# A transformer stack on one core: the order of stack loads and row maxima on the DMA queue of the attention

## The chip, the cores and the metric

The kernel runs on one core of a Trainium2 chip. The metric is the device time of one execution in microseconds. A core has five engines with instruction streams of their own (PE is TensorE, DVE is VectorE, ACT is ScalarE, POOL is GpSimd, SP is SyncE), which meet only at semaphores. Here SP computes nothing: its stream is one long list of DMA issues with waits between them.

## What is computed

Input `x` is 4 batches of 512 tokens with 288 channels, `cond` 4 x 288. Three transformer layers and a rotation follow each other. Each layer has the same attention, with 16 heads of 18 channels:

```python
mod = silu(c) @ w_adaln + b_adaln            # shift, scale, gate, twice
h = _modulate(_ln(x), sh_msa, sc_msa)
qkv = (h @ w_qkv + b_qkv).reshape(B, N, 3, nh, hd).transpose(2, 0, 3, 1, 4)
q, k, v = (qkv[0], qkv[1], qkv[2])
attn = softmax(einsum('bhqd,bhkd->bhqk', q, k) * hd ** (-0.5), axis=-1)
o = einsum('bhqk,bhkd->bhqd', attn, v).transpose(0, 2, 1, 3).reshape(B, N, C)
x = x + g_msa[:, None, :] * (o @ w_proj + b_proj)
```

Layer 0 goes on with a mixture of four experts (top 2 by a gate), layers 1 and 2 with a GELU block of width 1152. At the end each batch is rotated in a 64-dimensional subspace (a QR, a matrix exponential).

## The kernel before

**Precision and parts.** Products are made from float32r parts: each factor is split into a high and a low part. For the attention, `qkv(l, b)` makes the queries and keys of batch b in five chunks (m = 0 to 4, QN = 5). ACT copies a chunk from PSUM (L1310), DVE makes its low part (L2188, semaphore `s_r1`), and SP stores both to DRAM (L828, `qk_parts_d`, semaphores `s_pd`, one for each m). The chunk buffers are used again by the next batch.

**Rounds.** The attention of a layer is 16 rounds i (4 batches x 4 groups g of four heads, `b, g = divmod(i, HG)`). The scores of round i need two things in the tiles `q_stack` and `k_stack` of group g = i % 4:

- The stacks: `load_stacks(i)` gathers the parts of the group's heads from DRAM with eight DMAs (L808 to L811, four of 144 KB and four of 72 KB).
- A row with the negated maximum of each query's scores, so that the exponential stays in range: `place_max(i)` writes it with four small DMAs (L856), from the tile `minus_max_t`.

The maxima are made two rounds ahead. PE computes the scores of round i + 2 in PSUM once (`scores(l, i + 2, u)`, eight steps u, L1547), DVE reduces each to a maximum (`row_max`, L2196) and turns all of a round (`turn_max`, L2201, semaphore `s_mc`), SP places them, and PE computes the scores of the round again, transposed and less the maximum (`scores_t`, 16 steps, L1571, semaphore `s_st`). ACT takes the exponential (L1341) and PE multiplies it with the values (`use_probs`, L1580). PE's order in round i is, for u = 0 to 7: `scores_t(i, 2u)`, `scores(i + 2, u)`, `scores_t(i, 2u + 1)`, and at some u a `use_probs`. The first `scores(i + 2, 0)` waits for the stacks of round i + 2, the first `scores_t(i, 0)` for the maximum of round i. So the stacks of i + 3 are first read in round i + 1.

**SP's order.** SP stores the parts of all batches in order. After the store (b, m) = (2, 0) it waits until the region of the stacks is free and loads stacks 0. After (3, 0) come `load_ones` (a row of ones in `k_stack`) and stacks 1; after the last store stacks 2, `place_max(0)` and stacks 3. Then follows the loop over rounds: wait until the scores of round i - 1 are done (`s_st` of 256 l + 16 i), `load_stacks(i + 3)` (into the tiles that round i - 1 has left), `place_max(i + 1)`. `parts_stored(B - 1)`, the wait for the stores of the last batch, stands in round 1. In round 12, after its `place_max(13)`, come `ffn_loads`: in layers 0 and 1 the stores of the next layer's gates, and in all layers the weights of the block behind the attention, 2.6 MB. `place_max(14)` and `place_max(15)` follow on the same queue.

**Start of the attention.** While PE makes `qkv(l, 3)`, it already computes the scores of round 0 for its maximum, then those of round 1, and then begins round 0.

**End of the attention.** In rounds 14 and 15 no scores two rounds ahead are left. PE turns the outputs of batch 0 (L1620, at the start of round 14) and the normalised rows (L1493) in between.

Of the kernel before, what the change touches and what calls it, by code (L numbers as in the profile page):

```python
# [15 lines left out]
B, N, C = 4, 512, 288  # L16
# [12 lines left out]
HG = HEADS // 4  # L29
QKC = 2 * C  # L30
QN = (QKC + P - 1) // P
# [47 lines left out]
def build(nc, x, cond, layers, l3_P, l3_W, l3_b, out):  # L79
    ctx = ExitStack()  # L80
    with ctx:
# [199 lines left out]
        def sem(name):  # L281
            return ctx.enter_context(nc.semaphore(name))
# [38 lines left out]
        s_st = sem("scores_t")  # L321
# [88 lines left out]
        def tn(l, s, b):  # L410
            if l == 0:
                return b if s == 0 else B + b
            return 2 * B + 12 * (l - 1) + (b if s == 0 else 3 + s + 2 * b)
# [50 lines left out]
        def chunk(m):  # L464
            return min(P, QKC - P * m)

        def part(i):
            return PT[0:chunk(i % QN), i % QN]
# [13 lines left out]
        def parts_in(l, b):  # L482
            return 16 * (B * l + b + 1)
# [28 lines left out]
        def first_set(l):  # L512
            return l - 1

        def sets_of(l):
            return [f for f, (a, _) in enumerate(SETS) if a == l]
# [84 lines left out]
        def _(sp):  # L601
            x_v = x.rearrange("b (t p) c -> b p t c", p=P)

            def load_k288(dst, w, bias, s):

                sp.dma_start(dst[:, 0:KC, :], w[0:KC * P, :].rearrange("(k p) n -> p k n", p=P)).then_inc(s, 16)
                for r in range(3):
                    sp.dma_start(dst[r * TAIL:(r + 1) * TAIL, KC, :], w[KC * P:C, :]).then_inc(s, 16)
                for r in range(2):
                    sp.dma_start(dst[T3 + r:T3 + r + 1, KC, :], bias.unsqueeze(0)).then_inc(s, 16)  # L610

            def load_ada(l, h):

                cols, s = slice(3 * C * h, 3 * C * (h + 1)), (s_ra, s_rb)[h]
                dst = ada(l)[h]
                sp.dma_start(dst[0:96, :, :], layers[l]["ada_w"][:, cols].rearrange("(k p) n -> p k n", p=96)).then_inc(s, 16)
                sp.dma_start(dst[96:97, 0, :], layers[l]["ada_b"][cols].unsqueeze(0)).then_inc(s, 16)
# [7 lines left out]
            def load_w1(f):  # L625
                w1, b1, _, _ = ffn_weights(f)
                load_k288(RAW1, w1, b1, s_ra)
# [32 lines left out]
            def load_gate(l, g):  # L660
                sp.wait_ge(s_gd, mods_stored(l))
                sp.dma_start((GMSA, GMLP)[g][:, :, :], GD[l][2 + 3 * g].partition_broadcast(P)).then_inc((s_gm, s_gl)[g], 16)
# [134 lines left out]
            for l in range(LAYERS):  # L797
                if l + 1 < LAYERS:
                    sp.wait_ge(s_wl, split_no["q", l, 3 * (KC + 1) - 1] + 1)
                    load_ada(l + 1, 0)  # L800
                def load_stacks(i):

                    b, g = divmod(i, HG)
                    for hf in range(2):
                        q, k = [QKD[l][:, b, C * w + 4 * HD * g:C * w + 4 * HD * (g + 1), :].rearrange("a (d f h) t -> f a d (h t)", f=2, h=2)[hf] for w in range(2)]
                        twice, once = slice(HALF * hf, HALF * hf + 2 * HD), slice(HALF * hf + 2 * HD, HALF * hf + STK)
                        Qg, Kg = [T[:, g].bitcast(F32).rearrange("p h t -> p (h t)") for T in (Q6, K6)]
                        sp.dma_start(Qg[twice], q[0:1].to_broadcast([2, HD, 2 * N]).rearrange("a d n -> d a n")).then_inc(s_ld[g], 16)  # L808
                        sp.dma_start(Kg[twice], k.rearrange("a d n -> d a n")).then_inc(s_ld[g], 16)
                        sp.dma_start(Qg[once], q[1]).then_inc(s_ld[g], 16)  # L810
                        sp.dma_start(Kg[once], k[0]).then_inc(s_ld[g], 16)  # L811

                def parts_stored(b):
                    for i in range(PARTS):
                        sp.wait_ge(s_pd[i], parts_in(l, b))


                def load_ones():

                    for hf in range(2):  # L820
                        row = slice(HALF * hf + STK, HALF * hf + STK + 1)
                        sp.dma_start(K6[row].bitcast(F32).rearrange("o g h n -> o (g h n)"), ONED).then_inc(s_or, 16)

                for b in range(B):
                    for m in range(QN):
                        i = QN * (B * l + b) + m
                        sp.wait_ge(s_r1, i + 1)
                        sp.dma_start(QKD[l][:, b, P * m:P * m + chunk(m), :].rearrange("a p t -> p a t"),  # L828
                                     part(i).bitcast(F32)).then_inc(s_pd[m], 16)
                        if (b, m) == (2, 0):  # L830
                            sp.wait_ge(s_one, 16)
                            sp.wait_ge(s_tr, 3 * tn(l, 1, 0))
                            sp.wait_ge(s_lo, tn(l, 1, 0))
                            parts_stored(0)
                            load_stacks(0)
                        if (b, m) == (3, 0):
                            load_ones()
                            load_stacks(1)
                    if l == 0 and b == 2:
                        sp.wait_ge(s_wl, split_no["p", 0] + 1)  # L840
                        load_ada(1, 1)
                    if l >= 1 and b == 0:
                        sp.wait_ge(*((s_cb, 2 * B) if l == 1 else (s_xr, NT * (sets_of(l - 1)[-1] + 1))))
                        load_gate(l, 1)
                    if l == 0 and b == 0:
                        sp.wait_ge(s_mod, 1)
                        load_k288(RAWP, layers[0]["out_w"], layers[0]["out_b"], s_rb)
                        store_gates(0)

                def place_max(i):  # L850

                    g = i % HG
                    sp.wait_ge(s_mc, 16 * l + i + 1)
                    row = Q6[STK:HALF + STK + 1:HALF, g].bitcast(F32).rearrange("f h t -> f (h t)").rearrange("f (r k p) -> f r k p", k=4, p=32)
                    for k in range(4):
                        sp.dma_start(row[:, :, k, :], MXT[32 * k:32 * k + 16, g % 2, :]).then_inc(s_mr[g % 2], 16)  # L856

                load_stacks(2)
                place_max(0)
                load_stacks(3)  # L860
                if l == 0:
                    load_gate(0, 0)
                    load_gate(0, 1)
                f0 = first_set(l)

                def ffn_loads():
                    if l + 1 < LAYERS:
                        store_gates(l + 1)
                        sp.wait_ge(s_mod, l + 2)
                    else:  # L870
                        sp.wait_ge(s_wl, split_no["p", l] + 1)
                    load_w1(f0)
                    if l + 1 < LAYERS:
                        sp.wait_ge(s_gd, mods_stored(l + 1))
                    load_w2(f0)

                for i in range(B * HG):
                    if i == 1:
                        parts_stored(B - 1)
                    if 1 <= i and i + 3 < B * HG:  # L880
                        sp.wait_ge(s_st, 256 * l + 16 * i)
                        load_stacks(i + 3)
                    if i + 1 < B * HG:
                        place_max(i + 1)
                    if i == B * HG - HG:
                        ffn_loads()
                if l == 0:
                    load_mlp_cols()
                if l + 1 < LAYERS:
                    load_mods(l + 1)  # L890
                if l == 0:
                    moe_loads()

                for f in sets_of(l):
                    if l + 1 < LAYERS:
                        sp.wait_ge(s_wl, split_done("1", f, HM - 1))
                        load_k288(RAWQ, layers[l + 1]["qkv_w"], layers[l + 1]["qkv_b"], s_ra)
                        sp.wait_ge(s_wl, split_done("2", f, HM - 1))
                        load_k288(RAWP, layers[l + 1]["out_w"], layers[l + 1]["out_b"], s_rb)
                        sp.wait_ge(s_xa, NT * (l + 1))  # L900
                        load_gate(l + 1, 0)
                if l + 2 < LAYERS:
                    sp.wait_ge(s_wl, split_no["p", l + 1] + 1)
                    load_ada(l + 2, 1)
# [2028 lines left out]
```

## Time and profile before

| | us |
|---|---|
| median of 3 runs | 1626.18 |
| lowest, highest | 1621.65, 1626.41 |
| the profiled execution | 1626.41 |
| its span | 1624.6 |
| PE busy in it | 1468.2 |
| DVE, ACT, POOL busy | 1200.0, 935.8, 742.6 |

The profile is of one execution. "Busy" is the time in which an engine has an instruction running. Times in the views are microseconds from the start of the span. The attention of layer 0 lies at about 113 to 274 us, that of layer 1 at 825 to 990 and that of layer 2 at 1249 to 1410.

### The profile page before, as it was taken

How to read it: one execution, taken by the hardware profiler on the slowest of the kernel's cores; microseconds unless marked ns; L12 is line 12 of the kernel's file. 1: busy time of each engine (PE TensorE's matmuls, PEld its weight loads, DVE VectorE, ACT ScalarE, POOL GpSimd, SP SyncE). 2: the span in 40 equal slices, each digit the busy share in tenths (PEclk: the TensorE clock that was granted, in tenths of full speed). 3: DMA queues.
4: the chain of work that ended last, by engine and by line, in shares of the span. 5: the costliest groups of instructions: out<-in, count | busy, mean ns of one | idle time of the engine just before them, and what ended most of it. 6: DMA issues, size and time to landing. Idle time of an engine off the chain costs nothing.

```text
span 1624.6 us, 26535 instructions
## 1 busy us (share of the span) xinstructions
PE 1468.2 (90%) x8965; PEld 1004.3 (62%) x8965; DVE 1200.0 (74%) x2217; ACT 935.8 (58%) x1690; POOL 742.6 (46%) x1651
## 2 busy tenths in 40 slices
PE   5989999887899998896789998899898999989998
PEld 4743334666799987785533334788784333468885
DVE  7578997756688777657589995677867999775653
ACT  3437886442566654565368886444643888764442
POOL 0556640255364553016656657666765666520000
PEclk9989999989999999999889999999998999999999
DMA  6574334025955554425743351211056333300001
GB/s 176 146 227 100 88 88 95 16 45 95 245 145 144 151 149 116 129 78 182 221 102 88 89 147 5 46 5 19 4 158 188 92 89 89 93 1 1 1 0 59
DMA packets 103331, 158.90 MB, mean 98 GB/s; under 512 B 34836, under 2 KB 69382, under 8 KB 103064
## 3 DMA queue, kind: packets, MB, share of 16 engines
q1 hardware_dynamic: 96668, 142.35, 29.7%
q0 software_dynamic: 6528, 14.85, 8.1%
q8 instruction: 72, 1.18, 0.3%
q14 instruction: 63, 0.52, 0.1%
HBM read 113.45 MB, written 39.10 MB: 94 GB/s over the span
## 4 chain that ended last, share of the span: by engine, by line
PE 63%; DVE 17%; DMA 5%; issue 4%; SPq 4%; ACT 4%; POOL 2%; another core or an unknown queue 0%; DVEq 0%; ACTq 0%; POOLq 0%
PE psum L1436 18%; PE psum L1571 12%; PE psum L1580 10%; PE psum L1738 6%; PE psum L1547 5%; PE psum L1875 5%; DVE minus_max L2196 2%; PE psum L1493 2%; DVE bn L2118 1%; POOL slot_tokens_d L1026 1%; DMA raw_a<-in_L_cond_b 1%; DVE x_norm L2140 1%; PE psum L1620 1%; DMA q_stack<-minus_max_t 1%; DVE hid_lo L2625 1%
## 5 line engine op out<-in xcount | busy, mean ns | idle before, releaser
L2196 DVE TENSOR_REDUCE minus_max<-psum 128x2 fp32r<-128x1024 f32 x384 | 452.2, 1220 | 48.9 <-PE psum L1547 48.6
L1341 ACT ACTIVATE probs<-psum 128x512 f32<-128x512 f32 x768 | 403.9, 605 | 127.3 <-PE psum L1571 126.9
L1571 PE MATMUL psum<-q_stack,k_stack 55*128 55x512 f32 x768 | 280.4, 465 | 8.6 <-ACT probs L1341 6.2
L1571 PEld LDWEIGHTS psum<-q_stack,k_stack 55*128 55x128 f32 x768 | 128.9, 192 | 245.5 <-ACT probs L1341 188.6
L1547 PE MATMUL psum<-k_stack,q_stack 54*128 54x512 f32 x768 | 234.4, 471 | 23.2 <-DVE minus_max L2196 17.7
L1436 PE MATMUL psum<-x_split,w_hi 128*128 128x512 f32 (+1 forms) x684 | 243.5, 399 | 13.0 <-DVE x_tail L2157 4.6
L952 POOL TENSOR_TENSOR qr_m<-qr_m 64x8 f32<-64x8 f32 (+35 forms) x544 | 191.9, 353 | 42.6
L1580 PE MATMUL psum<-probs,o_t 128*19 128x512 f32 x1536 | 204.5, 605 | 3.7
L947 POOL TENSOR_TENSOR qr_m<-qr_rows 64x288 f32<-64x288 f32 (+31 forms) x64 | 47.0, 735 | 248.1 <-DMA qr_rows<-qr_rows 248.1
L1436 PEld LDWEIGHTS psum<-x_split,w_hi 128*128 128x128 f32 x684 | 129.3, 191 | 38.3 <-issue 10.8
L1436 PE MATMUL psum<-x_split,w_lo 128*128 128x512 f32 (+1 forms) x342 | 131.9, 386 | 0.0
L1547 PEld LDWEIGHTS psum<-k_stack,q_stack 54*128 54x128 f32 x768 | 99.3, 194 | 52.5 <-DVE minus_max L2196 35.9
L1390 ACT ACTIVATE hid_f<-psum 128x512 f32<-128x512 f32 x72 | 42.9, 596 | 134.9 <-PE psum L1436 133.3
L1738 PE MATMUL psum<-w_hi,hid_hi 128*128 128x288 f32 x360 | 107.6, 299 | 4.4 <-DVE hid_lo L2478 4.1
L1249 ACT ACTIVATE hid_f<-psum 128x512 f32<-128x512 f32 (+1 forms) x99 | 55.2, 558 | 96.2 <-PE psum L1436 89.4
L2478 DVE TENSOR_TENSOR hid_lo<-hid_f,hid_hi 128x512 fp32r<-128x512 f32 (+1 forms) x99 | 66.6, 673 | 56.1 <-ACT hid_hi L1201 54.7
L1738 PE MATMUL psum<-w_hi,hid_lo 128*128 128x288 f32 x360 | 107.0, 297 | 0.0
L1436 PE MATMUL psum<-x_split,wqkv_hi 128*128 128x512 f32 (+1 forms) x240 | 91.7, 423 | 16.9 <-DVE qk_parts L2188 10.5
L1738 PE MATMUL psum<-w_lo,hid_hi 128*128 128x288 f32 x360 | 106.9, 297 | 0.0
L1039 POOL DMA_INDIRECT tile_rows<-moe_rows_d,tile_tokens x40 | 44.0, 1099 | 109.1 <-DMA tile_tokens<-slot_tokens_d 99.6
L2625 DVE TENSOR_TENSOR hid_lo<-hid_f,hid_hi 128x512 fp32r<-128x512 f32 x72 | 51.6, 717 | 52.8 <-ACT hid_hi L1216 52.2
L1875 PE MATMUL psum<-w_hi,hid_hi 128*128 128x288 f32 x288 | 87.3, 303 | 2.1 <-issue 1.2
(402 smaller groups left out, 3178.2 us busy)
## 6 DMA issues: line engine op xcount, KB each, us to landing
qk_parts_d<-qk_parts SPq DMA_DIRECT2D x48, 512.0 KB, 6.2
q_stack<-qk_parts_d SPq DMA_DIRECT2D x96, 144.0 KB
k_stack<-qk_parts_d SPq DMA_DIRECT2D x96, 144.0 KB
raw_b<-in_L_cond_w SPq DMA_DIRECT2D x30, 432.0 KB, 4.1
raw_a<-in_L_cond_w SPq DMA_DIRECT2D x30, 384.0 KB
q_stack<-qk_parts_d SPq DMA_DIRECT2D x96, 72.0 KB
k_stack<-qk_parts_d SPq DMA_DIRECT2D x96, 72.0 KB
moe_out_d<-branch SPq DMA_DIRECT2D x9, 576.0 KB, 3.1
```

Source lines behind the costliest of these rows:

```text
L952: step(gp.tensor_tensor(QM1[:, :, 0:h], QM1[:, :, 0:h], QM1[:, :, n - h:n], ALU.add))
L1249: act.activation(HF[:, j % 2, 0:width(t)], psum[:, j % 2, 0:width(t)], ACT.Gelu_apprx_tanh).then_inc(m_g, 1)
L1341: act.activation(PE_[:, v // 4, 2 * hf + pr, :], psum[:, score_bank(16 * i + v), :], ACT.Exp, scale=SCALE).then_inc(s_e, 1)
L1436: i = pe.matmul(dst, a, r, start=(n == 0), stop=(n == len(terms) - 1))
L1547: mm = pe.matmul(psum[:, bank + hf, :], Q6[half(hf, STK), g, pr, P * qt:P * qt + P], K6[half(hf, STK), g, pr, :], start=True, stop=True)
L1571: pe.matmul(psum[:, score_bank(n), :], K6[rows, g, pr, P * kt:P * kt + P], Q6[rows, g, pr, :], start=True, stop=True).then_inc(s_st, 1)
L1580: mm = pe.matmul(psum[32 * h:32 * h + VW, 6, :], values_of(b, kt)[:, g, h, 0:VW], PE_[:, kt, h, :], start=(kt == 0), stop=(kt == TT - 1))
L1738: mm = pe.matmul(psum[:, 4 + q, 0:C], h[:, m % 3, c], w[:, m, :], start=(m == 0 and n == 0), stop=(m == HM - 1 and n == 2))
L1875: mm = pe.matmul(psum[:, 4 + t, 0:C], h[:, m % 3, c], w[:, m, :], start=(m == 0 and n == 0), stop=(m == HM - 1 and n == 2))
L2196: dve.tensor_reduce(MX[:, i % 2, u:u + 9:8], psum[:, o:o + 2, :], AX.X, ALU.max, negate=True).then_inc(s_mx, 1)
L2478: dve.tensor_tensor(HL[:, m % 3, 0:w], HF[:, j % 2, 0:w], HH[:, m % 3, 0:w].bitcast(F32), ALU.subtract).then_inc(m_h, 1)
L2625: dve.tensor_tensor(HL[:, m % 3, :], HF[:, i % 2, :], HH[:, m % 3, :].bitcast(F32), ALU.subtract).then_inc(s_h, 1)
```

## The change

Only SP's stream is changed, in four ways, the same in each layer:

- `load_stacks(1)` comes right after the last store of batch 2, `load_ones` and `load_stacks(2)` after the store (3, 1).
- The wait for the stores of the last batch comes ahead of `place_max(0)`.
- In the loop over rounds `place_max(i + 1)` comes ahead of `load_stacks(i + 3)`.
- `load_stacks(i + 3)` waits for one more score, the first of round i.

```diff
@@ -833,9 +833,11 @@
                             parts_stored(0)
                             load_stacks(0)
-                        if (b, m) == (3, 0):
+                        if (b, m) == (2, QN - 1):
+                            load_stacks(1)
+                        if (b, m) == (3, 1):
                             load_ones()
-                            load_stacks(1)
+                            load_stacks(2)
@@ -855,7 +857,7 @@
-                load_stacks(2)
+                parts_stored(B - 1)
                 place_max(0)
                 load_stacks(3)
@@ -875,13 +877,11 @@
                 for i in range(B * HG):
-                    if i == 1:
-                        parts_stored(B - 1)
-                    if 1 <= i and i + 3 < B * HG:
-                        sp.wait_ge(s_st, 256 * l + 16 * i)
-                        load_stacks(i + 3)
                     if i + 1 < B * HG:
                         place_max(i + 1)
+                    if 1 <= i and i + 3 < B * HG:
+                        sp.wait_ge(s_st, 256 * l + 16 * i + 1)
+                        load_stacks(i + 3)
                     if i == B * HG - HG:
                         ffn_loads()
```

## Rows read from the trace of the kernel before

**Rows 1.** The page, busy time of each engine.

```profile
PE 1468.2 (90%) x8965; PEld 1004.3 (62%) x8965; DVE 1200.0 (74%) x2217; ACT 935.8 (58%) x1690; POOL 742.6 (46%) x1651
```

**Rows 2.** Who waited for the placed maxima (minus_max_t): us in total, times.

```profile
  PE psum L1571: 2.4, 3
```

**Rows 3.** Timeline of PE, one steady round: start, us, engine, line, operation, count.

```profile
188.44 0.73 PE L1547 MATMUL psum<-k_stack,q_stack 54*128 54x512 f32 x2
...
198.95 0.73 PE L1547 MATMUL psum<-k_stack,q_stack 54*128 54x512 f32 x2
```

**Rows 4.** Timeline of DVE, the turns of the maxima: layer 0.

```profile
104.16 0.21 DVE L2201 STREAM_TRANSPOSE minus_max_t<-minus_max 128x32 f32<-128x32 f32 x1
...
189.00 0.21 DVE L2201 STREAM_TRANSPOSE minus_max_t<-minus_max 128x32 f32<-128x32 f32 x1
...
199.52 0.21 DVE L2201 STREAM_TRANSPOSE minus_max_t<-minus_max 128x32 f32<-128x32 f32 x1
```

**Rows 5.** Timeline of SP's DMA issues, all layers.

```profile
97.39 5.13 SPq L828 DMA_DIRECT2D qk_parts_d<-qk_parts  x4
...
109.18 2.29 SPq L856 DMA_DIRECT2D q_stack<-minus_max_t  x4
...
187.55 0.83 SPq L808 DMA_DIRECT2D q_stack<-qk_parts_d  x1
...
192.62 2.26 SPq L856 DMA_DIRECT2D q_stack<-minus_max_t  x4
...
788.82 0.91 SPq L808 DMA_DIRECT2D q_stack<-qk_parts_d  x1
...
1242.38 2.32 SPq L856 DMA_DIRECT2D q_stack<-minus_max_t  x4
...
1281.49 0.82 SPq L808 DMA_DIRECT2D q_stack<-qk_parts_d  x1
...
1286.20 0.31 SPq L811 DMA_DIRECT2D k_stack<-qk_parts_d  x1
```

**Rows 6.** DMA view of 1281 to 1286.5, and of the last stores in layer 2.

```profile
DMA packets 157, 0.47 MB, mean 85 GB/s; under 512 B 46, under 2 KB 46, under 8 KB 156
...
q_stack<-qk_parts_d SPq DMA_DIRECT2D x2, 144.0 KB
...
qk_parts_d<-qk_parts SPq DMA_DIRECT2D x1, 256.0 KB, 6.1
```

**Rows 7.** Windows: length, busy us (instructions) of each engine, PEclk, DMA share, GB/s.

```profile
975.00:975.50 0.50, 0.04 (x4) 0.00 (x0) 0.50 (x1) 0.00 (x0) 0.50 (x2) 1.00 0.08 15
...
977.00:980.50 3.50, 3.50 (x18) 3.17 (x17) 0.05 (x1) 1.00 (x2) 2.77 (x11) 0.52 0.28 4
...
1286.20:1288.50 2.30, 2.30 (x16) 0.95 (x16) 2.07 (x3) 1.78 (x4) 1.81 (x8) 1.00 0.56 173
...
1289.00:1289.50 0.50, 0.41 (x5) 0.17 (x8) 0.50 (x2) 0.50 (x2) 0.42 (x2) 1.00 0.17 39
```

**Rows 8.** The chain that ended last: start us, us from issue to landing.

```profile
110.98 2.29 DMA q_stack<-minus_max_t
...
968.90 7.44 DMA q_stack<-minus_max_t
```

**Rows 9.** Timeline of PE at the ends; in brackets idle before, and what ended it.

```profile
262.79 0.49 PE L1571 MATMUL psum<-q_stack,k_stack 55*128 55x512 f32 x2 [0.53 <-DMA q_stack<-minus_max_t]
263.21 1.97 PE L1620 MATMUL psum<-ident,o_t 128*128 128x128 f32 x16
...
798.20 0.80 PE L1547 MATMUL psum<-k_stack,q_stack 54*128 54x512 f32 x2 [4.42 <-issue]
...
976.38 0.51 PE L1571 MATMUL psum<-q_stack,k_stack 55*128 55x512 f32 x2 [1.34 <-DMA q_stack<-minus_max_t]
976.82 3.59 PE L1620 MATMUL psum<-ident,o_t 128*128 128x128 f32 x16
...
1248.72 0.63 PE L1571 MATMUL psum<-q_stack,k_stack 55*128 55x512 f32 x1
```

## The prediction

> **What bounds the kernel now.** I read the page first, then who waits for the row maxima, then one steady attention round on SP, PE and DVE, the DMA traffic of such a round, and last the two ends of each layer's attention. The page says PE: busy 1468.2 of 1624.6 us [rows 1]. The change touches only the order of DMA issues on SP's queue, so the question is what PE loses there to late transfers. It is little: PE stood 2.4 us in all, three times, for a placed maximum [rows 2]: at the start of layer 0 and in round 14 of layers 0 and 1. That is nearly the whole prize of the change.
>
> A steady round takes 10.51 us: TensorE starts L1547, the first products of the maxima two rounds on, at 188.44 and at 198.95 [rows 3]. In it SP issues eight stack DMAs from 187.55 on and four maximum DMAs from 192.62 to 194.88 [rows 5]: 5.07 and 2.26 us. Both are used at the next round's start, near 198.9. So the stacks have 6.3 us after their last issue and the maxima 4.0. Neither is waited for in a steady round.
>
> **The rounds.** The change puts `place_max(i + 1)` ahead of `load_stacks(i + 3)`. DVE turns that maximum at 189.00 to 189.21 and the next at 199.52 to 199.73 [rows 4]. The second is the maximum whose products began at 188.44, so a turn is ready 11.29 us after its first product. SP started the stacks at 187.55, when the scores ended; now it waits for the turn, issues the four small DMAs (2.26 and two gaps of 0.04: 2.35 with the rest) and only then the stacks. The new wait for the first score of round i ends sooner than that and costs nothing. So the stack DMAs start 11.29 + 2.35 = 13.64 us after L1547 of round i began, and their data must be there when L1547 of round i + 2 begins, 21.02 us after it. Cover left, from the first issue to the last landing: 7.4 us. If it fails, PE waits in order with the rest of its round behind it, and ACT and DVE wait for PE.
>
> How long does it take? Stack DMAs were issued from 1281.49, the last at 1286.20 (4.71 after the first) [rows 5]. At 1286.5 only 0.47 MB of all traffic had moved, while eight DMAs are 4 x 144 + 4 x 72 KB = 864 KB, 0.885 MB [rows 6]. The rest went at 173 GB/s until 1288.5 and had faded to 39 GB/s by 1289.0 [rows 7]: the bytes end near 1289.0, 7.5 after the first issue. The landing comes later than the bytes: in layer 1 traffic was down to 15 GB/s at 975.0 to 975.5, and the landing released PE at 976.38 [rows 7, 9], so about 0.8 later. That makes 8.3. The small maximum DMAs no longer run among the last stack bytes, so I take 8.1. Below, the bound is 4.71 + 2.3 = 7.0 (2.29 is a maximum DMA's time from its last issue to landing [rows 8]), which costs nothing. Above, stack 0 of layer 1, issued from 788.82 with stores right behind it, released PE at 798.20 [rows 5, 9]: 9.4.
>
> With 8.1 the transfer is 0.7 us late. The loop goes over two rounds (maximum of round i, stacks, round i + 2), so a layer loses 0.7 us per two rounds. Twelve rounds of a layer wait for such a load: 6 x 0.7 = 4.2 us, and three layers **12.6 us** (0 at 7.4 or less, 18 x 2.0 = 36 at 9.4).
>
> The Trainium skill, "DMA: Bandwidth & Descriptors", section "Anatomy of one DMA", puts one DMA at about 2.0 us and its bytes at 436 GB/s. By that the last 72 KB would be there 4.71 + 2.2 = 6.9 us after the first issue, inside the cover, and this term would be 0. The trace speaks against using it here, since about half the bytes still stood in the queue at the last issue [rows 6].
>
> **The end of the attention.** In round 14 of layers 0 and 1 the chain runs through SP: `place_max(14)` is issued behind `ffn_loads` and lands as late as 7.44 us after its last issue [rows 8], since 2.6 MB of weights are ahead of it. PE stood 0.53 us in layer 0 and 1.34 us in layer 1 for it [rows 9]. SP's block of a round now starts at the turn, 189.25 instead of 187.55, so in round 12 `ffn_loads` and with them this landing come 1.7 us later. Where the rounds are already 0.7 late, 0.7 of it is counted: 1.0 each, **2.0 us**. In layer 2 no gate stores are ahead of the weights and PE did not wait at all: 0 (1.7 if that slack is gone).
>
> After the 1.34 us in layer 1 the granted clock was 0.52 from 977.0 to 980.5, so mostly 1.2 GHz [rows 7]; the 16 turns behind it (L1620) then took 3.59 us, against 1.97 in layer 0, where PE had stood only 0.53 us [rows 9]. Layer 0 would now stand about 1.5 us, and I expect it to pay the same difference: **1.6 us** (0 if the clock stays).
>
> **The start.** `load_stacks(1)` and `load_stacks(2)` go ahead of stores of the last batch, and `place_max(0)` now waits until all those stores have landed. In layer 0 it was issued at 109.18, behind stacks 2, though its maximum was ready at 104.37 [rows 4, 5]. It landed at 113.3 and released PE, which had stood 0.5 us [rows 2, 8]: a gain here is bounded by 0.5. Now the same issues stand ahead of it, with three stores as the last of them, so the last store is issued at 109.1 at the latest. But of the 5.13 us of the four stores at 97.39 [rows 5] most is SP held up by a full queue (one store takes 0.45 where nothing holds it); with such stalls gone I get 104.2. With the 6.1 us of the last store in layer 2 [rows 6] it lands at 110.3; I add 0.7 for the stacks just ahead: 111.0, which is 1.8 later than 109.18, and `place_max(1)` behind it has as little slack. **1.8 us** (0.5 to 3.8). In layer 2 PE starts its scores only at 1248.72, behind DVE's maxima, and `place_max(0)` was issued at 1242.38 [rows 5, 9]; issued at 1244 it ends at 1246.3 and lands by 1248: 0, at most 1 each for layers 1 and 2. Nobody waited for stacks 1 and 2, so their earlier issue brings nothing, and `load_ones` is needed only at the first score.
>
> **Sum.** 12.6 + 2.0 + 1.6 + 1.8 = 18.0 us. The profiled execution took 1626.41 us (span 1624.6 and 1.8 around it); the median of the three is 1626.18, 0.2 lower. 1626.4 + 18.0 = 1644.
>
> **Rivals.** *Stacks land in time* (7.4 us or less, where the page's arithmetic ends too): the rounds cost nothing, the end 2 x 1.7 = 3.4, the clock 1.6, the start 1.8: 6.8 us, 1633; with the clock kept and the short start 0.5 + 3.4, 1630. For it: the threshold is only 0.7 under my value. Against: the bytes left at the last issue.
> *Nothing shows*: stacks in time, the start hidden, and of the 3.4 at the end half is taken up, since in round 14 PE has ACT and DVE to wait for afterwards: 1628.
> *Stacks much later*: 8.8 us, nearer to the 9.4 with other traffic beside them: 18 x 1.4 = 25, and 3.5 for the rest: 1655.
> *Faster*: maxima land sooner, and all that PE lost to them comes back: the 2.4 us [rows 2] and layer 1's low clock, 1.6: 4.0 us, 1622. It decides at `place_max(14)`: it must land before PE's 975.04 of layer 1, so its weights would have to go out over 1.3 us sooner than now. Against: they go out behind a block that starts later.
>
> **How the numbers follow.** Forecast 0.57, stacks in time 0.20, nothing shows 0.12, much later 0.06, faster 0.05. 0.3% is 4.9 us, about what a measurement of this kernel tells from no change. Stacks in time lies on both sides of it, half each: slower 0.57 + 0.10 + 0.06 = 0.73, rounded to 0.74; same 0.21. The faster rival's 4.0 us lies short of the 4.9; I leave its 0.05 with faster, as its clock part may be larger. The likeliest case alone reaches from 1636 (landing 7.7) to 1652 (8.5). The range takes in the other cases, down to 1629 and up to 1655, and leaves out about 2 in 10.
>
> **What would show it.** In the changed profile PE stands at L1547 at the round starts, and the turns L2201 are about 10.9 us apart instead of 10.52. If they stay 10.5 apart, the stacks landed in under 7.4. Round 14: PE's wait for the maximum is 1.5 us or more in both layers, with a low clock behind it in layer 0. Start: `place_max(0)` goes out at about 111 in layer 0. I am wrong if PE's first score there comes before 113.4, or if the maximum of round 14 is not later against the rounds than now.

## The result and the profile after

The changed kernel takes 1668.3 us (median of 4 runs, 1660.73 to 1675.86), the kernel before 1623.91 us in the same comparison (4 runs, 1620.05 to 1626.41). The ratio is **1.0275**, interval 1.0221 to 1.0331: about 44 us slower. I had forecast 1644 and a range of 1629 to 1655. The direction was right and the time outside the range.

The profiled execution of the changed kernel took 1662.81 us, with a span of 1661.1 against 1624.6. The page, to be read against [rows 1]:

```profile
PE 1482.7 (89%) x8965; PEld 1010.7 (61%) x8965; DVE 1195.7 (72%) x2217; ACT 939.4 (57%) x1690; POOL 737.6 (44%) x1651
...
L1571 PE MATMUL psum<-q_stack,k_stack 55*128 55x512 f32 x768 | 280.6, 471 | 16.7 <-DMA q_stack<-minus_max_t 10.4
...
L1547 PE MATMUL psum<-k_stack,q_stack 54*128 54x512 f32 x768 | 231.0, 481 | 45.5 <-DMA k_stack<-qk_parts_d 22.1
```

The instruction counts are the same. PE is busy 14.5 us longer for the same work (the mean granted clock fell from 0.963 to 0.951), and it now stands 22.1 us for stacks and 10.4 us for placed maxima, where before it stood 2.4 us for maxima [rows 2] and 0.2 us for stacks. Three ways of losing time, then: waits for stacks, waits for maxima, and a lower clock.

**Where they lie.** The turns of the maxima (DVE L2201) count the rounds. In the profile after, the third and the fifteenth turn of layer 1, with those around its first long wait between them:

```profile
849.45 0.21 DVE L2201 STREAM_TRANSPOSE minus_max_t<-minus_max 128x32 f32<-128x32 f32 x1
859.96 0.21 DVE L2201 STREAM_TRANSPOSE minus_max_t<-minus_max 128x32 f32<-128x32 f32 x1
874.88 0.21 DVE L2201 STREAM_TRANSPOSE minus_max_t<-minus_max 128x32 f32<-128x32 f32 x1
885.41 0.21 DVE L2201 STREAM_TRANSPOSE minus_max_t<-minus_max 128x32 f32<-128x32 f32 x1
...
992.63 0.21 DVE L2201 STREAM_TRANSPOSE minus_max_t<-minus_max 128x32 f32<-128x32 f32 x1
```

Twelve rounds took 143.18 us, against 126.50 before. Layers 0 and 2 took 133.86 and 133.46 against 126.25 and 126.48. So the steady rounds lost 7.6, 16.7 and 7.0 us, **31.3** of the 36.5 us between the spans. A late round is followed by one of the old length: 14.92, then 10.53. PE's rows at the late ones (and at the first score of layers 0 and 2 and in round 14, which are the maxima's):

```profile
117.63 0.76 PE L1571 MATMUL psum<-q_stack,k_stack 55*128 55x512 f32 x1 [4.89 <-DMA q_stack<-minus_max_t]
...
276.23 0.51 PE L1571 MATMUL psum<-q_stack,k_stack 55*128 55x512 f32 x2 [2.11 <-DMA q_stack<-minus_max_t]
276.66 2.77 PE L1620 MATMUL psum<-ident,o_t 128*128 128x128 f32 x16
...
861.83 0.80 PE L1547 MATMUL psum<-k_stack,q_stack 54*128 54x512 f32 x2 [1.93 <-DMA k_stack<-qk_parts_d]
886.71 0.50 PE L1547 MATMUL psum<-k_stack,q_stack 54*128 54x512 f32 x2 [1.37 <-DMA k_stack<-qk_parts_d]
909.40 0.79 PE L1547 MATMUL psum<-k_stack,q_stack 54*128 54x512 f32 x2 [1.62 <-DMA k_stack<-qk_parts_d]
...
1005.14 0.80 PE L1571 MATMUL psum<-q_stack,k_stack 55*128 55x512 f32 x2 [1.93 <-DMA q_stack<-minus_max_t]
1005.87 3.67 PE L1620 MATMUL psum<-ident,o_t 128*128 128x128 f32 x16
...
1278.85 0.76 PE L1571 MATMUL psum<-q_stack,k_stack 55*128 55x512 f32 x1 [1.43 <-DMA q_stack<-minus_max_t]
```

**The landing.** SP's issues of the stacks that released PE at 886.71, in the profile after, and the windows behind their last issue (columns as in [rows 7]):

```profile
875.76 1.64 SPq L858 DMA_DIRECT2D q_stack<-minus_max_t  x3
877.45 0.83 SPq L808 DMA_DIRECT2D q_stack<-qk_parts_d  x1
...
882.16 0.31 SPq L811 DMA_DIRECT2D k_stack<-qk_parts_d  x1
```

```profile
882.20:883.20 1.00, 1.00 (x11) 0.67 (x7) 0.61 (x2) 0.81 (x2) 0.75 (x1) 1.00 0.56 160
...
884.20:885.20 1.00, 1.00 (x9) 0.18 (x1) 1.00 (x2) 0.65 (x2) 0.00 (x0) 1.00 1.24 132
885.20:886.00 0.80, 0.14 (x1) 0.00 (x0) 0.39 (x2) 0.60 (x1) 0.00 (x0) 1.00 0.71 73
886.00:886.70 0.70, 0.00 (x0) 0.00 (x0) 0.00 (x0) 0.00 (x0) 0.00 (x0) 1.00 0.05 6
```

The issues are as long as before (4.71 us from first to last). The bytes run on for about 4 us behind the last issue (73 GB/s until 886.0, then a thin rest), and the landing is 9.26 us after the first issue. Over 23 loads of the three layers whose landing ended a wait of PE, it came 8.2 to 10.2 us after the first issue, 9.0 in the mean. The cover was 7.8 us, not 7.4. Layer 2, where the clock held, shows it in one round of the profile after (PE, DVE, SP, PE):

```profile
1369.73 0.50 PE L1547 MATMUL psum<-k_stack,q_stack 54*128 54x512 f32 x2 [0.51 <-DMA k_stack<-qk_parts_d]
1380.35 0.21 DVE L2201 STREAM_TRANSPOSE minus_max_t<-minus_max 128x32 f32<-128x32 f32 x1
...
1382.92 0.86 SPq L808 DMA_DIRECT2D q_stack<-qk_parts_d  x1
...
1391.91 0.50 PE L1547 MATMUL psum<-k_stack,q_stack 54*128 54x512 f32 x2 [0.54 <-DMA k_stack<-qk_parts_d]
```

From the first product to the end of the turn it is 10.83 us where I took 11.29, then 2.36 to the first stack load, then 8.99 to its landing: 22.18 us for two rounds, 11.09 each. Three rounds in a row there were 11.05 to 11.08 us long.

**The clock.** Windows of the profile after, behind two waits in layer 0, three in layer 1 and two in layer 2 (the granted clock is the third number from the end):

```profile
152.76:160.00 7.24, 7.16 (x47) 2.82 (x47) 6.47 (x6) 5.64 (x12) 3.79 (x10) 1.00 0.41 78
208.78:212.70 3.92, 3.92 (x17) 1.43 (x19) 2.36 (x2) 1.58 (x3) 3.26 (x12) 0.58 0.16 43
...
861.80:869.00 7.20, 7.17 (x33) 2.95 (x33) 4.43 (x4) 3.65 (x7) 5.90 (x20) 0.56 0.34 103
886.70:893.00 6.30, 6.29 (x39) 2.66 (x39) 5.51 (x5) 4.70 (x10) 4.71 (x14) 1.00 0.27 82
909.40:920.00 10.60, 10.60 (x47) 4.50 (x47) 6.17 (x6) 5.54 (x11) 5.81 (x15) 0.53 0.41 90
...
1314.30:1322.00 7.70, 7.62 (x49) 3.05 (x51) 6.92 (x6) 6.08 (x12) 3.50 (x8) 1.00 0.51 96
1336.60:1343.00 6.40, 6.39 (x39) 2.65 (x39) 5.63 (x5) 4.80 (x10) 4.14 (x12) 1.00 0.33 86
```

Behind PE's waits of 1.93 and 1.62 us in layer 1 the granted clock was 0.56 and 0.53, mostly the 1.2 GHz level. The turns at 874.88 and 923.60 came 4.4 and 5.2 us late for them, 2.5 and 3.6 more than the waits. It was low for a shorter time behind waits of 1.43 us (208.78, layer 0) and of 1.41 and 1.39 us (935.47 and 959.17, layer 1). But behind 1.55 us (152.76) it stayed at 1.00, as it did behind 1.37, 1.22 and 1.10 us. So the length of a wait does not by itself tell whether the clock falls.

The waits for stacks within the twelve rounds sum to 6.0, 8.3 and 6.2 us, 20.5 in all. So 10.8 of the 31.3 are not waits: 1.6, 8.4 and 0.8 us in layers 0, 1 and 2. The twelve rounds as one window show what they are (before in layer 1, then after in layers 0, 1 and 2):

```profile
838.51:965.01 126.50, 125.51 (x772) 47.99 (x769) 115.63 (x108) 105.05 (x205) 78.12 (x217) 1.00 0.39 91
```

```profile
130.10:263.96 133.86, 126.77 (x767) 47.90 (x764) 115.36 (x108) 105.97 (x205) 63.57 (x174) 0.99 0.33 85
849.45:992.63 143.18, 133.96 (x767) 51.49 (x764) 115.59 (x109) 105.67 (x205) 89.47 (x249) 0.92 0.36 81
1291.39:1424.85 133.46, 126.22 (x773) 47.99 (x769) 115.56 (x108) 106.20 (x205) 81.96 (x230) 1.00 0.36 87
```

With the same products PE was busy for 8.4 us longer in layer 1, at a mean clock of 0.92. In layers 0 and 2 (125.29 and 125.49 us busy before) it was 1.5 and 0.7 us longer, at 0.99 and 1.00. Together that is 10.6 us, the part which no wait accounts for; in layers 0 and 1 it goes with the low clock, in layer 2 the clock does not explain it.

### The profile page after: what moved, and what is told of

It reads as the page before. It is cut to its first block, busy times and chain, and to the rows that moved or that the text cites. A ratio compares the mean times of both kernels' runs of the same rounds, so it can differ in the third digit from the quotient of the medians.

```text
span 1661.1 us, 26535 instructions
## 1 busy us (share of the span) xinstructions
PE 1482.7 (89%) x8965; PEld 1010.7 (61%) x8965; DVE 1195.7 (72%) x2217; ACT 939.4 (57%) x1690; POOL 737.6 (44%) x1651
## 4 chain that ended last, share of the span: by engine, by line
PE 52%; DVE 16%; DMA 11%; SPq 10%; issue 5%; ACT 4%; POOL 2%; another core or an unknown queue 0%; DVEq 0%; ACTq 0%; POOLq 0%
PE psum L1436 18%; PE psum L1571 7%; PE psum L1580 6%; DMA k_stack<-qk_parts_d 6%; PE psum L1738 6%; PE psum L1875 4%; PE psum L1547 4%; SPq L809 3%; SPq L808 2%; SPq L810 2%; PE psum L1493 2%; POOL slot_tokens_d L1026 1%; DVE bn L2118 1%; DMA raw_a<-in_L_cond_b 1%; PE psum L1620 1%
## 5 line engine op out<-in xcount | busy, mean ns | idle before, releaser
L1571 PE MATMUL psum<-q_stack,k_stack 55*128 55x512 f32 x768 | 280.6, 471 | 16.7 <-DMA q_stack<-minus_max_t 10.4
L1547 PE MATMUL psum<-k_stack,q_stack 54*128 54x512 f32 x768 | 231.0, 481 | 45.5 <-DMA k_stack<-qk_parts_d 22.1
L1580 PE MATMUL psum<-probs,o_t 128*19 128x512 f32 x1536 | 211.5, 625 | 3.6
L952 POOL TENSOR_TENSOR qr_m<-qr_m 64x8 f32<-64x8 f32 (+35 forms) x544 | 187.6, 345 | 42.6
```

The lines of the kernel that those rows point to most:

```text
L952: step(gp.tensor_tensor(QM1[:, :, 0:h], QM1[:, :, 0:h], QM1[:, :, n - h:n], ALU.add))
L1547: mm = pe.matmul(psum[:, bank + hf, :], Q6[half(hf, STK), g, pr, P * qt:P * qt + P], K6[half(hf, STK), g, pr, :], start=True, stop=True)
L1571: pe.matmul(psum[:, score_bank(n), :], K6[rows, g, pr, P * kt:P * kt + P], Q6[rows, g, pr, :], start=True, stop=True).then_inc(s_st, 1)
L1580: mm = pe.matmul(psum[32 * h:32 * h + VW, 6, :], values_of(b, kt)[:, g, h, 0:VW], PE_[:, kt, h, :], start=(kt == 0), stop=(kt == TT - 1))
```

## The experiments

Ratios are against the kernel before, run beside each. "Steady rounds" is what the twelve rounds between third and fifteenth turn lost in layers 0, 1 and 2.

| kernel | ratio | interval | steady rounds lost, us |
|---|---|---|---|
| the change | 1.0275 | 1.0221 to 1.0331 | 7.6, 16.7, 7.0 |
| rounds_only | 1.0274 | 1.0235 to 1.0313 | 11.0, 14.3, 14.4 |
| swap_16i | 1.0230 | 1.0183 to 1.0276 | 12.2, 14.7, 12.0 |
| fill | 1.0225 | 1.0195 to 1.0255 | 10.2, 11.0, 10.3 |
| swap_dose | 1.0611 | 1.0555 to 1.0666 | 36.5, 33.7 (layer 2: a turn is missing from the trace) |
| start_only | 1.0028 | 1.0011 to 1.0045 | 2.9, -0.1, 0.0 |
| start_no_wait | 1.0015 | 0.9992 to 1.0038 | 1.0 in layer 0 |
| turn_wait | 1.0077 | 1.0053 to 1.0102 | 0.9, 0.9, 0.9 |
| half_bytes | 1.0025 | 1.0001 to 1.0049 | 2.3, 0.7, 1.1 |
| split | 0.9999 | 0.9981 to 1.0018 | 0.1, -0.1, -0.1 |
| ffn_later | 0.9997 | 0.9977 to 1.0017 | 0.1, -0.2, 0.0 |
| best | 0.9982 | 0.9967 to 0.9998 | 0.0, -0.2, 1.6 |

**rounds_only**: the kernel before with only the loop over rounds changed (and `parts_stored` left in round 1).

```diff
-                    if 1 <= i and i + 3 < B * HG:
-                        sp.wait_ge(s_st, 256 * l + 16 * i)
-                        load_stacks(i + 3)
                     if i + 1 < B * HG:
                         place_max(i + 1)
+                    if 1 <= i and i + 3 < B * HG:
+                        sp.wait_ge(s_st, 256 * l + 16 * i + 1)
+                        load_stacks(i + 3)
```

> Only the loop over rounds is changed as in the change (place_max before load_stacks, one more score waited for); the start is as before. Theory A (in the rounds the stacks land about 9 us after their first issue, PE waits for them, and in layer 1 the longer waits also bring the low clock): the trace of the changed kernel lost 7.6, 16.7 and 7.0 us between turns 2 and 14 of layers 0, 1 and 2 and about 1.5 us behind each; so 30 to 36 us slower than before, ratio 1.018 to 1.022. Theory B (the new start, with place_max(0) behind the wait for all stores, sets the later rounds off and costs most): at most 12 us, ratio under 1.008.

Median 1664.95 us. The loop alone costs as much as the whole change, more than either theory allowed. Its loss is spread otherwise over the layers than in the change (table), with waits of 1.57 and 1.82 us and a low clock behind them in layer 2 as well. In layer 0 a wait of only 0.91 us was enough, as PE's row and the window behind it show:

```profile
239.95 0.51 PE L1547 MATMUL psum<-k_stack,q_stack 54*128 54x512 f32 x2 [0.91 <-DMA k_stack<-qk_parts_d]
```

```profile
240.00:243.00 3.00, 3.00 (x15) 1.03 (x15) 2.36 (x2) 1.57 (x3) 0.00 (x0) 0.55 0.02 3
```

**start_only**: the loop of before, with the other two edits: stacks 1 and 2 earlier, `parts_stored` ahead of `place_max(0)`.

```diff
-                        if (b, m) == (3, 0):
-                            load_ones()
+                        if (b, m) == (2, QN - 1):
                             load_stacks(1)
+                        if (b, m) == (3, 1):
+                            load_ones()
+                            load_stacks(2)
...
-                load_stacks(2)
+                parts_stored(B - 1)
                 place_max(0)
```

> Only the start of each attention is changed as in the change (stacks 1 and 2 earlier, the wait for the stores of the last batch before place_max(0)); the rounds are as before. Theory A: place_max(0) of layer 0 is issued at about 112.7 and PE's first score comes 4.2 us later, in layer 2 about 1.4 us later, layer 1 0; the mixture of experts behind layer 0 takes up some 2 us: 2 to 6 us slower, ratio 1.001 to 1.004. Theory B: 20 us or more, ratio over 1.012.

Median 1624.14 us, as expected. The first score of layer 0 waits for its maximum:

```profile
116.19 0.76 PE L1571 MATMUL psum<-q_stack,k_stack 55*128 55x512 f32 x1 [3.65 <-DMA q_stack<-minus_max_t]
```

From layer 1 on its rounds are those of before. Start and rounds are separate costs, and the start is the small one.

**start_no_wait**: as start_only, with `parts_stored` left in round 1, so that nothing holds `place_max(0)` back.

```diff
-                parts_stored(B - 1)
                 place_max(0)
...
+                    if i == 1:
+                        parts_stored(B - 1)
```

> As start_only, but the wait for the stores of the last batch stays in round 1. Stacks 1 and 2 go out earlier, and place_max(0) waits only for its maximum. Theory A (all of the start's loss is the wait): place_max(0) of layer 0 goes out at 105 to 106, PE starts its scores at 112.9 instead of 113.4, no loss left: 0 to 1 us faster than before, ratio 0.999 to 1.000. Rival (the moved stacks delay the stores and the copies of ACT that wait for them, or three stores land in the way): 2 us slower or more, ratio over 1.001.

Median 1620.52 us. SP's timeline, and PE's row that waited (lines are one higher here):

```profile
104.03 2.71 SPq L858 DMA_DIRECT2D q_stack<-minus_max_t  x4
```

```profile
114.23 0.76 PE L1572 MATMUL psum<-q_stack,k_stack 55*128 55x512 f32 x1 [1.69 <-DMA q_stack<-minus_max_t]
```

`place_max(0)` was issued 8.67 us sooner than in the change, yet PE was released only 10.2 us after that issue. I had expected the first score at 112.9, and it came at 114.23. The chain that ended last gives the time of the last of the four small DMAs from its issue to its landing:

```profile
105.81 8.28 DMA q_stack<-minus_max_t
```

Here eight stack loads and three stores had been issued just ahead. In the kernel before eight stack loads stood there and no store, and it took 2.29 us [rows 5, 8]. Free of the wait, the order still brings nothing over the kernel before, where this maximum landed at 113.3. The Trainium skill, "DMA: Bandwidth & Descriptors", section "Queues, rings and completion order", says that each DMA engine takes the descriptors of one queue in order; the 8.28 us behind the stores fit that. But all traffic together was also higher, 186 GB/s or more in every microsecond until the landing, while in the kernel before it fell from 139 to 36 GB/s between 109.2 and 113.3. The two are not separated.

**turn_wait**: the kernel before, with `load_stacks(i + 3)` also waiting for the turn, but still ahead of `place_max`.

```diff
                         sp.wait_ge(s_st, 256 * l + 16 * i)
+                        sp.wait_ge(s_mc, 16 * l + i + 2)
                         load_stacks(i + 3)
```

> The kernel before, but each load_stacks in the rounds also waits for the turned maximum of round i + 1 (1.7 us later than now), with place_max still behind it. So the stacks start 2.35 us sooner than in the change, at the turn itself. Theory A (PE waits because stacks are issued 4 us later and take 9.0 us to land; cover from issue to use 7.8): here the cover is 7.8 + 2.3 = 10.1 us, the stacks land in time; the maxima go out 7.4 us after the turn and land 2.3 to 3 us later, 9.7 to 10.4, just at their use (9.6 us after the turn): 0 to 15 us slower, turns mostly at 10.5 apart, PE waits for q_stack<-minus_max_t and none for k_stack, ratio 1.000 to 1.009. Theory B (any later start of the stacks runs into traffic that slows them): waits for k_stack as in the change, ratio over 1.015.

Median 1632.51 us. Issued at the turn, 2.35 us ahead of where the change has them, the stacks are in time: PE waited 0.2 us for stacks. What it waited for now was the maxima behind them:

```profile
PE psum L1572 <- DMA q_stack<-minus_max_t: 6.9, 8, 2.2
...
PE psum L1548 <- DMA k_stack<-qk_parts_d: 0.2, 1, 0.2
```

Two of these waits, 2.23 and 2.24 us, are those of round 14 in layers 0 and 1. The profiled execution (1628.49 us) is 4 us under the median, and where those 4 us lie is not known.

**swap_16i**: rounds_only with the loads' wait at 16 i instead of 16 i + 1.

```diff
-                        sp.wait_ge(s_st, 256 * l + 16 * i + 1)
+                        sp.wait_ge(s_st, 256 * l + 16 * i)
```

> rounds_only without the one more score: load_stacks waits for 16 i scores, not 16 i + 1. Theory A: SP reaches this wait only after place_max, 2.5 us later than the score is done, so the added score costs nothing: the same as rounds_only, ratio 1.020 to 1.031, waits for k_stack the same. Rival (the added score carries a part of the loss): ratio under 1.015.

Median 1661.62 us, intervals overlapping with rounds_only. The added score in the wait costs nothing that can be seen, as forecast.

**swap_dose**: rounds_only with that wait at 16 i + 7, so that the stacks leave later still.

```diff
-                        sp.wait_ge(s_st, 256 * l + 16 * i + 1)
+                        sp.wait_ge(s_st, 256 * l + 16 * i + 7)
```

> rounds_only with a wait for 16 i + 7 scores: the seventh score of a round is done about 4.3 us after L1547 began, so the stacks start about 1.4 us later than in rounds_only (2.9 us after). Theory A (round time is half of: first product to stack issue, 13.2 us, plus 9.0 landing, as soon as that is over 10.5): the stacks of round i + 3 now follow round i's seventh score, cover falls by 1.4, waits of 1.1 a round become about 1.8 to 2.5 each and come in more rounds: turns 11.8 apart or more, at least 20 us over rounds_only, ratio 1.04 to 1.055; the longer waits also bring the low clock more often. Rival (the loss comes from disorder in the queues, not from lateness): within 5 us of rounds_only.

Median 1724.94 us, above the expected 1.055. PE waited 61.3 us for stacks (24.3 in rounds_only), and the mean clock was 0.929 against 0.949. The later the stacks leave, the more is lost, in waits and in clock.

**half_bytes**: rounds_only, with each of the eight loads carrying half of every row; same count, same order. The scores of the other half are made from an older round's data.

```diff
...
-                        sp.dma_start(Qg[once], q[1]).then_inc(s_ld[g], 16)
-                        sp.dma_start(Kg[once], k[0]).then_inc(s_ld[g], 16)
+                        sp.dma_start(Qg[once, :C2], q[1][:, :C2]).then_inc(s_ld[g], 16)
+                        sp.dma_start(Kg[once, :C2], k[0][:, :C2]).then_inc(s_ld[g], 16)
...
-                        load_stacks(i + 3)
+                        load_stacks(i + 3, N)
```

> The loop change alone, with the eight stack loads of a round carrying only the first half of each row (the other half keeps an older round's data, so the scores of those columns are wrong); the number of loads, their order and waits are those of the change. Theory A (the bytes set the landing: 864 KB against some 170 GB/s of what is left at the last issue): the landing comes about 2 us sooner, 7.0 us after the first issue, inside the cover, turns 10.5 us apart, ratio 0.998 to 1.005. Theory B (the number of loads, their issue and their fixed time set it): landing stays near 9.0, turns 11.0 apart, ratio 1.018 to 1.028.

Median 1628.17 us. Windows of a round whose first load was issued at 916.05, from its last issue on:

```profile
920.80:921.80 1.00, 1.00 (x6) 0.41 (x4) 0.76 (x1) 1.00 (x3) 0.78 (x4) 1.00 0.34 119
921.80:922.80 1.00, 1.00 (x9) 0.14 (x8) 1.00 (x2) 1.00 (x3) 0.85 (x4) 1.00 0.11 35
922.80:923.80 1.00, 1.00 (x11) 0.72 (x7) 0.97 (x3) 0.46 (x2) 0.81 (x3) 1.00 0.00 0
```

The bytes end 6.8 us after the first issue instead of some 9. PE's waits for stacks fall from 24.3 to 2.5 us, and of the loss of 0.0274 only 0.0025 is left. With the same eight loads in the same places, half the bytes take nine tenths of it away: the lateness is a matter of bytes, not of the number of loads.

**split**: the kernel before, with the loads of the second half moved behind `place_max`, those of the first half left ahead of it.

```diff
-                        load_stacks(i + 3)
+                        load_stacks(i + 3, (0,))
                     if i + 1 < B * HG:
                         place_max(i + 1)
+                    if 1 <= i and i + 3 < B * HG:
+                        load_stacks(i + 3, (1,))
```

> Each round issues the four stack loads of the first half at the scores' end, then waits for the turn and places the maximum, then issues the four loads of the second half; all else is the kernel before. Theory (the stacks are late because all eight loads wait for the turn, and the eight take some 9 us through one queue): now only four stand behind the turn, half of the issues and bytes, 2.4 us of issuing instead of 4.7, so the last lands some 6.5 to 7.5 us after the turn's block, inside the 7.8 us of cover: turns 10.5 us apart, ratio 0.999 to 1.005. Rival (the landing is late because of the position behind the turn alone, a fixed time and not the amount): the last load is still issued late, turns about 11 us apart and ratio 1.015 to 1.025.

Median 1622.32 us. Only four loads stand behind the turn, and every steady round is back at 10.5 us. The last load goes out 5.4 us after the turn, against 7.1 in the change, so this kernel alone does not separate bytes from issue time; half_bytes does. The position behind the turn is harmless for half the loads: what fails is all eight there.

**fill**: rounds_only, with three 128-column products that are overwritten, put on PE ahead of its wait for the stacks. PE's wait for DVE (`s_mx`), which stood behind that for the stacks, is moved ahead of the three products.

```diff
+                pe.wait_ge(s_mx, 128 * l + 8 * i + u - 1)
                 if u == 0:
+                    if i >= 2:
+                        for _ in range(3):
+                            pe.matmul(psum[:, 0, 0:P], IDN[:, :], IDN[:, :], start=True, stop=True)
                     pe.wait_ge(s_ld[g], LOAD * (B * l + b + 1))
-                pe.wait_ge(s_mx, 128 * l + 8 * i + u - 1)
```

> rounds_only with three 128-column fp32 products on PE (about 0.2 us each, results overwritten) ahead of PE's wait for the stacks of round i + 2. They take 0.6 us where PE would stand anyway. Theory A with the clock (a third to a half of the loss is PE at 1.2 GHz behind waits of over 1.4 us: in the changed kernel's layer 1 16.7 us were lost with only 8.8 us of waits): gaps get 0.6 us shorter, the clock falls less often, turns 11.2 apart at least, 24 to 32 us slower than before, ratio 1.015 to 1.020, 10 us or more faster than rounds_only. Rival (the clock is a side effect, or the gaps stay long enough): same as rounds_only or up to 8 us slower, ratio 1.027 or more.

Median 1656.47 us (1655.64 to 1660.14). The ratio lies between the ranges of the two theories and bears out neither in full. The 1.4 us that I named as the length behind which the clock falls does not hold: 1.55 us did not bring it down, and 1.39 and 0.91 us did. Most rounds take 11.33 us, which is 0.79 more than 10.54, and nearly no wait is left (2.6 us in 4). Windows of layer 1 where the changed kernel had its low clocks:

```profile
855.00:875.00 20.00, 19.83 (x126) 8.54 (x127) 16.98 (x17) 15.55 (x30) 10.67 (x28) 1.00 0.38 80
900.00:920.00 20.00, 19.83 (x128) 8.48 (x124) 16.98 (x17) 15.24 (x31) 11.74 (x31) 1.00 0.39 78
```

With PE's waits filled the clock stays at 1.00 through the steady rounds of all three layers, and although each round carries 0.79 us of useless work (9.5 us of each layer's loss of 10.2 to 11.0), the kernel is no slower than rounds_only, by the medians 0.5% faster; the intervals overlap. So the low clock comes with the waits and not with the work. Its size is read from the windows of the profile after, not from this kernel.

**ffn_later**: the kernel before, with `ffn_loads` in round 13 instead of 12.

```diff
-                    if i == B * HG - HG:
+                    if i == B * HG - HG + 1:
```

> The kernel before with ffn_loads one round later, behind place_max(14) and ahead of place_max(15). Theory A (the maximum of round 14 is late because 2.6 MB of weights are ahead of it in the queue): PE's waits of 0.53 and 1.34 us in round 14 go, with the low clock behind the second one (1.6 us); but place_max(15) is now behind the weights and waits only if it lands later than a round after; landing 7.4 us after issue it should be just late or just in time: 0 to 3.5 us faster, ratio 0.998 to 1.000. Rival (the wait moves to round 15): PE stands 0.5 to 3 us for the maximum in round 15, no gain.

Median 1619.67 us. The waits of round 14 [rows 9] are gone, but no gain could be measured.

**best**: start_no_wait and ffn_later together.

> The earlier stacks of the change at the start with parts_stored left in round 1, and the feed-forward weights issued one round later; the loop is that of the kernel before. Each of the two alone measured 1.0015 and 0.9997. If they add, 0.999 to 1.003; if the placed maximum of round 14 is worth its 1.3 us and its low clock, 0.997 to 1.000 at best. No version so far beats the kernel before by over 0.3%, and this one is not expected to.

Median 1620.63 us against 1623.88. It is ahead of the kernel before by 0.2% only, under the 0.3% that such a measurement tells from no change.

## Why the prediction failed

- **What bounds the kernel: right.** PE stood little for SP's transfers before, and the change had little to win: even best finds 0.2%.
- **The rounds: right mechanism, size wrong; this is the step that failed.** "With 8.1 the transfer is 0.7 us late" and 12.6 us for it. Measured: 31.3, of which 20.5 are waits for stacks. Their term was mis-sized at the landing: "the bytes end near 1289.0, 7.5 after the first issue". My own row there [rows 7] still has 39 GB/s in 1289.0 to 1289.5, and the next half microsecond of the kernel before still moved 10:

```profile
1289.50:1290.00 0.50, 0.50 (x8) 0.00 (x0) 0.50 (x2) 0.50 (x2) 0.40 (x2) 1.00 0.07 10
1290.00:1290.50 0.50, 0.50 (x6) 0.19 (x4) 0.50 (x1) 0.50 (x2) 0.42 (x2) 1.00 0.00 0
```

  A wait needs the last byte, so the end of the tail counts, not the point where it fades. I took a rate for an end; with the end at 1290.0 and the same 0.8 behind it I would have had 9.3, against the measured mean of 9.0. The cover was mis-sized the other way, 7.4 for 7.8, since the 11.29 of a steady round becomes 10.83 once PE starts late. With 9.0 and 7.8 a load is 1.2 late, 18 x 1.2 = 21.6 us, and PE's waits for stacks came to 22.1 (20.5 within the twelve rounds).
- **The clock in the rounds: left out, a second step that failed.** I counted a low clock behind the long wait of round 14 alone, [rows 7, 9], and none in the rounds. Single waits there reached 1.9 us, since the landings are spread over 2 us (8.2 to 10.2), and 10.8 us were lost beyond the waits, 8.4 of them in layer 1. My upper case, landing in 8.8 us and 1655, left this out as well: with 10.8 more it would have been 1666, against 1662.81 in the profile and 1668.3 as the median. fill shows that the clock stays up when the waits are filled.
- **The bound I did not use.** The upper bound of 9.4 us, "36 at 9.4", came from one whole landing read in the trace (with stores right behind it); 8.1 was put together from parts. The whole one was nearer to the measured 9.0, and the case beside it had 0.06 of my chances.
- **The skill's arithmetic.** The 6.9 us of "Anatomy of one DMA" (the Trainium skill, "DMA: Bandwidth & Descriptors") was 2.1 below the measured 9.0. The section gives that arithmetic for DMAs issued from GpSimd, while these are issued from SP, so the prediction took it beyond what it is for. I set it aside for the bytes still standing at the last issue, and half_bytes shows that this was the right ground: with half of them the landing is early enough.
- **The end of the attention: right, but for half of the clock term.** Round 14's wait rose from 0.53 to 2.11 and from 1.34 to 1.93 us: 1.6 and 0.6, together 2.2 for the forecast 2.0. Layer 0's 16 turns behind it took 2.77 instead of 1.97, 0.8 us of the forecast 1.6. Beside the rounds all of it is small.
- **The start: right sign, low.** Forecast 1.8 with `place_max(0)` at 111.0; it was issued at 112.70, since the last store took 8.71 us, where I had 6.8 (the chain of the profile after):

```profile
103.83 8.71 DMA qk_parts_d<-qk_parts
```

  PE began 4.2 us later than before, at 117.63, just over my upper bound of 3.8. The row before:

```profile
113.41 0.76 PE L1571 MATMUL psum<-q_stack,k_stack 55*128 55x512 f32 x1 [0.50 <-DMA q_stack<-minus_max_t]
```

  Layer 2, held at "0, at most 1", waited 1.43 us; layer 1 did not wait, as forecast. start_only puts the whole edit at 1.0028, that is 4.5 us (1.8 to 7.3 by its interval).
- **The earlier stacks 1 and 2 bring nothing: right** (start_no_wait).
- **What was between the layers.** PE's first score of layer 1 is only 10.9 us later than before where at round 14 of layer 0 it had been 13.4 late (276.23 against 262.79); 2.5 were won back between the two points. I have no row that says why.

Open: what decides whether the clock falls behind a wait, as 0.91 us was enough once and 1.55 us was not; and why layer 1 fell to the low clock more often than layers 0 and 2 (in rounds_only it fell in all three, so the layer itself may not be the cause). Each kernel has one profiled execution, and the split over the layers is that of one execution. That of the change is 5.5 us under the median of its runs: it explains 36.5 us of some 44.

## What to carry to other kernels

Before a load is moved behind another wait, add up three times from the trace: the issue time of all its DMAs, the time until traffic is at zero (not until it fades), and the landing behind that; then compare with the time left until use. If the sum is over the cover, move only the part that need not go first: four of eight loads behind the turn cost nothing, eight cost 2.7%. And price a stall of TensorE in two parts, its length and a low clock that may follow it: in the rounds of the change the waits made 20.5 us and the rest 10.8.

## What the runs showed of the hardware

- Eight gathering loads of 864 KB together, issued in 4.7 us, landed 9.0 us after the first issue (8.2 to 10.2); with half the bytes in the same eight, traffic was at zero after 6.8 (one round of half_bytes).
- The last of four DMAs of 2 KB took, from its issue to its landing, 3.0 us where SP had first waited for all stores (start of layer 0 in the change), 2.3 us behind eight stack loads [rows 8], 7.1 and 6.7 us behind weights of 2.6 MB, and 8.3 us behind eight stack loads and three stores (start_no_wait). All are from the chain that ended last.
- Waits of PE of 1.93 and 1.62 us in a stream otherwise busy were followed by 7 to 11 us at a granted clock of 0.53 to 0.56, one of 1.43 us by 3.9 us at 0.58. One of 1.55 us and those of 1.37, 1.22 and 1.10 us were followed by 1.00, but one of 0.91 us in rounds_only by 3 us at 0.55. With the waits filled by three small products a round it stayed at 1.00.
- For the same products in twelve rounds PE was busy 133.96 us at a mean granted clock of 0.92, and 125.51 us at 1.00 (layer 1, after and before).
